# A four-layer cross-attention network: the first layer's work in another order, and unused matmuls in TensorE's waits

### Which function is being tuned?

```python
k_win = k[:, :, idx].reshape(B, H, hd, T, W)          # W = 16
v_win = v[:, :, idx].reshape(B, H, hd, T, W)
dots = jnp.einsum('bhdt,bhdtw->bhtw', qh, k_win) * scale
attn = jax.nn.softmax(dots, axis=-1)
out = jnp.einsum('bhtw,bhdtw->bhdt', attn, v_win)
...
x = x + _L0_xattn_ref(_layernorm(x, axis=-1), ctx_4096, ...)
x = x + _L0_ffn_ref(_layernorm(x, axis=-1), ...)      # 8 experts of rank 16, soft gates
x = x + _L1_xattn_ref(...);  x = x + _L1_ffn_ref(...) # 16 heads of 96, 4 experts
x = x + _L2_xattn_ref(...);  x = x + _L2_ffn_ref(...) # 32 heads of 128, dense + experts
x = x + _L3_xattn_ref(...);  x = x + _L3_ffn_ref(...) # 32 heads of 128, 4-bit weights
```

### What was edited?

The four weight chunks are split at other windows of the score loop: ScalarE after windows 3, 4, 9, 10 (before: 4 to 7), GpSimd after 4, 5, 10, 11 (before: 10 to 13). GpSimd starts its score products only after all rows are normalised. GpSimd subtracts the maximum from 6 of the 16 tiles instead of 10, and VectorE takes the other four after its second and third product. All 32 value products go through pair sums (before: 26, and 6 were added singly); the last pair is added by VectorE, in halves, and TensorE's last two additions go bank pair by bank pair, so that the first half can be evicted before the second is summed. The ring has seven buffers, the seventh in the two staging buffers. A function `keep_busy` issues fp32r matmuls of 128 x 512 of the identity with itself into a bank that nothing reads before it is overwritten; it is called at places where TensorE then waits for another engine.

```diff
@@ -78 +78 @@
-    RING = 6
+    RING = 7
...
-    direct = lambda p, w: w >= W0 - 2 or (p == 0 and w < 2)
...
+    LAST = 2 * W0 - 2
+    released = [("acc_mm", 2 * j + 4) if j % 2 == 0 else ("pair", j // 2 + 1) for j in range(LAST)]
@@ -224 +215 @@
         mx0, o = at("max_l0", [P, D], F32, work + 3 * slot_bytes)
         rec, o = at("rec_l0", [P, D], F32, o)
         assert o <= nc.sbuf_usable_end
-        prod_at = (work, work + slot_bytes, work + 2 * slot_bytes, ht_rest, v0_at, v0_at + slot_bytes)
+        prod_at = (work, work + slot_bytes, work + 2 * slot_bytes, ht_rest, v0_at, v0_at + slot_bytes, stage_at)
         prod_of = [at(f"pv_prod{s}", [P, 4, D], F32, prod_at[s])[0] for s in range(RING)]
         with nc.psum_tensor("ps_acc", [P, 4, 512], F32) as ps_acc:
@@ -379 +370 @@
                     last = pe.matmul(out, sl, mh, start=False, stop=(k == n - 1))
                 return last
+            def keep_busy(bank, count):
+                for k in range(count):
+                    pe.matmul(ps[bank][:, :], ident_r[:, :], ident_r[:, :].unsqueeze(1).to_broadcast([P, 4, P]),
+                              start=True, stop=True)
             def norm_T(phase, t):
                 pe.wait_ge(sem("ln_xn"), phase * T + t + 1)
@@ -440 +437 @@
                 pe.wait_ge(sem("dots_ev"), W0 + 2)
-                def add_products(j):
+                def add_products(j, banks=range(4)):
                     p, w = steps0[j]
-                    if direct(p, w):
-                        pe.wait_ge(sem("pv"), j + 1)
+                    if j < LAST:
+                        pe.wait_ge(sem("pair"), j // 2 + 1)
                     else:
-                        pe.wait_ge(sem("pair"), pair_no[j] + 1)
-                    for d in range(4):
+                        pe.wait_ge(sem("last_pair"), banks[0] // 2 + 1)
+                    for d in banks:
                         if j == W0:
                             pe.wait_ge(sem("acc_ev"), d + 1)
                         pe.matmul(ps_acc[:, d, :], ident[:, :], prod_of[j % RING][:, d, :], start=(w == 0),
-                                  stop=(w == W0 - 1), skip_group_check=True).then_inc(sem("acc_mm"), 1)
+                                  stop=(w == W0 - 2), skip_group_check=True).then_inc(sem("acc_mm"), 1)
                 def weight_sum(w):
                     pe.wait_ge(sem("e_exp"), w + 1)
@@ -465 +462 @@
                 pe.wait_ge(sem("small_in"), SMALL)
                 pe.wait_ge(sem("e_cast"), 1)
-                for j in added:
-                    if j == W0:
-                        for w in range(W0 // 2, W0):
-                            weight_sum(w)
+                keep_busy("kT", 12)
+                for w in range(6):
+                    weight_sum(w)
+                for j in range(0, LAST - 2, 2):
                     add_products(j)
-                    if j < W0 and added.index(j) < W0 // 2:
-                        weight_sum(added.index(j))
+                    if 6 + j // 2 < W0:
+                        weight_sum(6 + j // 2)
+                for half in range(2):
+                    for j in (LAST - 2, LAST):
+                        add_products(j, (2 * half, 2 * half + 1))
                 pe.wait_ge(sem("rec"), 1)
+                keep_busy("y", 12)
                 for t in range(T):
                     out(t)
+                keep_busy("qT", 8)
                 norm_T(1, 0)
                 norm_T(1, 1)
@@ -552 +554 @@
                 low_rank(3)
                 if f is None:
                     dense(1)
+                if not off:
+                    keep_busy("oT", 8 if index else 4)
                 norm_T(phase, 4)
                 norm_T(phase, 5)
                 for t in range(2 if f is None else 1, 4):
                     dense(t)
+                if not off:
+                    keep_busy("oT", 6)
                 for t in range(4, 6):
                     low_rank(t)
                     norm_T(phase, t + 2)
@@ -574 +580 @@
                     pe.wait_ge(sem("dense_add"), T)
                 for t in range(4):
                     expand(t)
+                if not off:
+                    keep_busy("kT", 3)
                 gates_T(1)
                 for t in range(4, T):
                     expand(t)
@@ -673 +681 @@
                 n0 = l.n0
                 qkh_of = lambda n: qkh[parity[0]]
                 parity = [0]
+                keep_busy("qT", 6)
                 for t in range(4):
                     norm_T(phase, t)
                 pe.wait_ge(sem("ctx_lo"), KD)
@@ -684 +693 @@
                 pe.wait_ge(sem("ln_lo"), phase * T)
                 scores(n0)
                 last_i = l.groups // 2 - 1
+                pe.wait_ge(sem("x_ff"), phase // 2 * T)
                 for i in range(0, l.groups // 2):
                     for s in range(2 * T):
                         n = i * (2 * T) + (n0 + s)
                         def full_step():
                             u = (s + 2) % (2 * T)
+                            if i == 0 and s == 0 and l.norm_eps is not None:
+                                keep_busy("y", 9)
                             project(n + 2, u % T, slots[u // T], i * 2 + (s + 2) // T)
                             transpose_qk(n + 1)
                             transpose_p(n)
@@ -729 +741 @@
                 project_out(l.end - 1, T - 1, slots[1], 0, spare=6)
             windowed_attention()
+            keep_busy("qT", 4)
             for t in range(2, 4):
                 norm_T(1, t)
             pe.wait_ge(sem("x_l0"), T)
@@ -811 +824 @@
                     return act.activation(out, dots[:, w, :], ACT.Exp, scale=float(HD) ** -0.5)
                 def first_weights(w):
-                    if w < 6:
-                        act.wait_ge(sem("e_sub"), w // 2 + 1)
+                    if 6 <= w < 12:
+                        act.wait_ge(sem("e_sub_pool"), w - 5)
                     else:
-                        act.wait_ge(sem("e_sub_pool"), w - 5)
+                        act.wait_ge(sem("e_sub"), (w if w < 6 else w - 6) // 2 + 1)
                     if w >= 3:
                         act.wait_ge(sem("pv"), w - 2)
                     exp_of(w, e_bank(w)[:, :]).then_inc(sem("e_ps"), 1)
@@ -826 +839 @@
                     copy(e_bank(W0 + w)[:, :], dots[:, w, :]).then_inc(sem("e_ps"), 1)
                 def acc_out(d):
-                    act.wait_ge(sem("acc_mm"), 4 * (added.index(W0) - 1) + d + 1)
+                    act.wait_ge(sem("acc_mm"), 2 * W0 - 4 + d + 1)
                     copy(o_bh[:, d, :], ps_acc[:, d, :]).then_inc(sem("acc_ev"), 1)
                 for w in range(W0):
@@ -834 +847 @@
                     if w == 2:
                         act.wait_ge(sem("small_in"), SMALL)
                         copy(ident_r[:, :], ident[:, :]).then_inc(sem("e_cast"), 1)
-                    if 4 <= w < 4 + KD:
-                        cut_experts(F0, w - 4)
+                    if w in (3, 4, 9, 10):
+                        cut_experts(F0, (3, 4, 9, 10).index(w))
                 for w in range(W0):
                     first_weights(w)
                 for w in range(W0):
-                    if w == 3:
+                    if w == 6:
                         for d in range(4):
                             acc_out(d)
                     second_weights(w)
@@ -1163 +1176 @@
             pool.wait_ge(sem("l0_ev"), T + 3)
             pool.wait_ge(sem("pads"), 2)
+            pool.wait_ge(sem("ln_xn"), T)
             for w in range(W0):
                 if w >= 2:
                     pool.wait_ge(sem("sum_mm"), 3 * (w - 2) + 3)
                 pool.tensor_tensor(qk_p[w % 2][:, :, :], q0[:, :, :], K0[:, 0:3, w:w + D], ALU.mult).then_inc(sem("prod_p"), 1)
-                if w >= W0 - KD - 2 and w < W0 - 2:
-                    cut_experts(F0, (w - W0 + KD + 2,))
+                if w in (4, 5, 10, 11):
+                    cut_experts(F0, ((4, 5, 10, 11).index(w),))
             pool.wait_ge(sem("max_l0"), W0 + 1)
-            for w in range(6, W0):
+            for w in range(6, 12):
                 sub(dots[:, w, :], dots[:, w, :], mx0[:, :]).then_inc(sem("e_sub_pool"), 1)
             def pair_sum(j):
                 pool.wait_ge(sem("pv"), j + 2)
-                even, odd = prod_of[j % RING], prod_of[j % RING + 1]
+                even, odd = prod_of[j % RING], prod_of[(j + 1) % RING]
                 pool.tensor_tensor(even[:, :, :], even[:, :, :], odd[:, :, :], ALU.add).then_inc(sem("pair"), 1)
             def over_sum(k):
@@ -1186 +1200 @@
                 oo = o_bh[:, 2 * k:2 * k + 2, :]
                 pool.tensor_tensor(oo, oo, rec[:, :].unsqueeze(1).to_broadcast([P, 2, D]), ALU.mult).then_inc(sem("o_first"), 1)
-            for j in pair_no:
+            for j in range(0, LAST, 2):
                 if j == W0 + 10:
                     over_sum(0)
                     over_sum(1)
@@ -1320 +1334 @@
                 running_max(W0 - 2)
```

(18 more changed lines are left out.)

### What does the profiler show before the change?

One profiled execution on the slowest core, in us unless ns is written; L12 is line 12 of the kernel. 1 busy time (PEld: TensorE's weight loads), 2 busy tenths in 40 slices (PEclk: granted clock), 3 DMA queues, 4 the chain that ended last, 5 costly groups with the idle time before them and its releaser, 6 DMA issues.

```text
span 2088.8 us, 31188 instructions
## 1 busy us (share of the span) xinstructions
PE 1988.0 (95%) x11616; PEld 1673.4 (80%) x11616; DVE 1435.1 (69%) x2819; ACT 781.8 (37%) x1583; POOL 584.7 (28%) x390
## 2 busy tenths in 40 slices
PE   6678889999988999999999999799999999999999
PEld 2123579999986888888888888699899999999987
DVE  6797357777765676767666676667667667667685
ACT  2141344334344444443444443333333333343333
POOL 3686221001012222322322223222312213222212
PEclk9898689999987999999999999999999999999999
DMA  4101111001011101101110101110101001010001
GB/s 139 43 0 21 37 38 33 28 17 29 3 34 36 43 26 33 49 28 34 44 36 24 41 14 36 36 36 24 36 24 36 26 26 44 16 44 26 20 7 41
DMA packets 29637, 68.36 MB, mean 33 GB/s; under 512 B 6129, under 2 KB 7281, under 8 KB 29489
## 3 DMA queue, kind: packets, MB, share of 16 engines
q1 hardware_dynamic: 28016, 63.74, 10.1%
q10 hardware_dynamic: 1472, 2.62, 0.4%
HBM read 59.99 MB, written 2.10 MB: 30 GB/s over the span
## 4 chain that ended last, share of the span: by engine, by line
PE 86%; DVE 5%; POOL 4%; issue 3%; ACT 1%; DMA 1%; SPq 0%; DVEq 0%; POOLq 0%; ACTq 0%
PE ps_y L377 7%; PE ps_y L379 7%; PE ps_y L378 7%; PE ps_q L377 7%; PE ps_q L378 7%; PE ps_q L379 7%; PE ps_s L628 6%; PE ps_kv L379 6%; PE ps_kv L378 6%; PE ps_kv L377 6%; PE ps_qT L613 3%; PE ps_acc L452 2%; PE ps_oT L377 2%; PE ps_oT L379 2%; PE ps_oT L378 2%
## 5 line engine op out<-in xcount | busy, mean ns | idle before, releaser
L1124 POOL TENSOR_TENSOR rnorm<-meansq,mhalf 128x5 f32<-128x5 f32 (+1 forms) x128 | 159.2, 1244 | 964.2 <-DVE meansq L1509 964.2
L1505 DVE TENSOR_REDUCE sumsq<-squares 128x5 f32<-128x640 f32 (+1 forms) x128 | 113.5, 887 | 289.3 <-ACT squares L923 289.3
L377 PE MATMUL ps_kv<-wqkv_hi,hT_hi 128*128 128x256 f32 (+1 forms) x1024 | 290.5, 284 | 5.7 <-DVE qk_hat L1524 5.7
L379 PE MATMUL ps_kv<-wqkv_hi,hT_lo 128*128 128x256 f32 (+1 forms) x1024 | 290.3, 283 | 0.0
L378 PE MATMUL ps_kv<-wqkv_lo,hT_hi 128*128 128x256 f32 (+1 forms) x1024 | 289.9, 283 | 0.0
L757 ACT ACTIVATE oT_hi<-ps_oT 128x512 fp32r<-128x512 f32 (+2 forms) x256 | 117.8, 460 | 442.5 <-PE ps_oT L379 441.4
L377 PE MATMUL ps_y<-wo_hi,oT_hi 128*128 128x512 f32 x608 | 253.4, 417 | 3.3 <-DVE oT_lo L1245 3.2
L377 PE MATMUL ps_q<-wqkv_hi,hT_hi 128*128 128x512 f32 (+1 forms) x640 | 247.6, 387 | 0.0
L379 PE MATMUL ps_q<-wqkv_hi,hT_lo 128*128 128x512 f32 (+1 forms) x640 | 245.9, 384 | 0.0
L378 PE MATMUL ps_q<-wqkv_lo,hT_hi 128*128 128x512 f32 (+1 forms) x640 | 245.9, 384 | 0.0
L379 PE MATMUL ps_y<-wo_hi,oT_lo 128*128 128x512 f32 x608 | 240.6, 396 | 0.0
(11 more groups left out here) (304 smaller groups left out, 4176.1 us busy)
## 6 DMA issues: line engine op xcount, KB each, us to landing
stage<-in_l_qkv SPq DMA_DIRECT2D x64, 384.0 KB, 3.0
stage<-in_l_o SPq DMA_DIRECT2D x36, 512.0 KB, 3.7
stage<-in_l_qkv SPq DMA_DIRECT2D x16, 288.0 KB, 2.8
v_by_head<-v_padded SPq DMA_DIRECT2D x32, 66.0 KB, 2.3
x<-in_x ACTq DMA_DIRECT2D x4, 512.0 KB, 8.6
ctxn<-in_ctx SPq DMA_DIRECT2D x4, 512.0 KB, 10.6
ctxT<-in_ctxT SPq DMA_DIRECT2D x1, 2048.0 KB, 8.0
out_x<-x SPq DMA_DIRECT2D x8, 256.0 KB, 2.0
```

The lines of the kernel that those rows point to most:

```text
L377: pe.matmul(out, sh, mh, start=(k == 0), stop=False)
L379: last = pe.matmul(out, sl, mh, start=False, stop=(k == n - 1))
L1124: pool.tensor_tensor(rs[:, 0:k], ms[:, 0:k], mhalf[:, 0:k], ALU.pow).then_inc(sem("rnorm"), 1)
L1505: dve.tensor_reduce(ss[:, 0:nq], sq[:, 0:nq * d].rearrange("p (h c) -> p h c", h=nq), AX.X, ALU.add)\
```

### How fast was the old version?

| | before |
|---|---|
| median of 3 runs | 2090.47 us (2087.32 to 2091.82) |
| the profiled execution's own time | 2090.76 us |
| its span in the profile | 2088.8 us |
| PE (TensorE matmul) busy | 1988.0 us, 95% |
| DVE (VectorE) busy | 1435.1 us, 69% |
| ACT (ScalarE) busy | 781.8 us, 37% |
| POOL (GpSimd) busy | 584.7 us, 28% |

### What did the forecast say?

Before about 230 us a chain through all engines was taken to bound the kernel, afterwards TensorE's work, except at borders where its clock falls. 15.6 + 10 + 2 + 20 + 3 - 3 = 48 us, shaded to 46: 2044 us, range 2024 to 2066.

### What happened to the run time?

Change in run time: -2.5%.

The changed kernel takes 2037.51 us (median of 4 runs, 2033.72 to 2037.74) against 2089.4 us before (4 runs, 2087.32 to 2091.82): a ratio of 0.9747, interval 0.973 to 0.9764. Predicted were 2044 us, 2024 to 2066.

A forecast was written before the change was run, and what follows sets the result against it.

The forecast's parts named there:

- GpSimd's later start: Score loop, first layer: GpSimd starting its products later gives VectorE perhaps 2 us.
- Waits in the score loop: Score loop: with the weight splits moved, VectorE's two standstills of 6.81 and 8.76 us both go, 15.6 us gained.
- End of the value stage: Behind GpSimd's last pair sum: two TensorE additions instead of four, tail 7 us instead of 16.76, 10 us gained.
- First border: First feed-forward: fillers hold TensorE's full clock instead of 0.50; about 14.5 us less new waits, 10 us counted.
- Second border: Second feed-forward: the same 10 us as at the first, if the fillers ahead hold the clock.
- Other borders and the cost of the fillers: Remaining borders give some 3 us; 102 fillers take 24 us, mostly inside waits, 3 us on the path.
- The way to the other side: Clock falls anyway, fillers at half speed on the path: 49 us against 28 gained, 2112 us; slower given 0.02.

### Why was the prediction right in the sum, and where its terms were off?

- **Main cause.** The kernel went from 2089.4 to 2037.51 us through two things that overlap only at the first border (the first feed-forward, between the first and the second attention): the first layer's new order, and the unused matmuls (fillers) that hold TensorE's clock there. With the fillers left out the changed kernel took 2052.2 us, with the fillers alone in the old kernel (and the wait for the feed-forward's rows that came with them) it took 2068.38; the order is worth 37.8 us of 2090.0, the fillers 21.4 of 2089.83. Of the order's gain the other windows for the weight splits are 15.6 us, GpSimd's later start 5.7 and the value stage 8.9, each measured in the trace of a kernel with that part alone put back; 7 more lie at the first border, where the fillers alone would have given them too.
- **Waits in the score loop, forecast 15.6 us: right.** VectorE stood still for 6.81 and 8.76 us because ScalarE's program had the third and fourth weight chunk ahead of a score tile. Putting the old splits back brought the waits back (6.82 and 8.84 us), 15.62 us of that stage, and 2055.02 us in all.
- **GpSimd's later start, forecast 2 us: it helped VectorE as forecast, the size was off.** With GpSimd's wait for the normalised rows alone taken out the kernel took 2044.39 us, 6.9 more, and projections and scores 5.67 us more. The 2 us were an allowance with no row of its own behind it. The last three normalisations together took 7.04 us beside GpSimd's products, where one alone takes 0.55, and they stood on the path to the score products; behind them VectorE waited 2.23 us more for TensorE, at a clock of 0.50.
- **End of the value stage, forecast 10 us: near in size, but by luck, as half of it came another way.** From the last maximum to the last division 107.13 us became 97.24. The forecast let GpSimd's last pair sum end as far behind the maximum as before, and put all of the gain on TensorE's additions behind it, 16.76 us before. That took the last pair but one for the last; only 12.37 us stood behind the last. In the traces the last pair itself ends 90.02 us behind the maximum and not 94.76, although there are two pairs more, since GpSimd waits 5.3 us for VectorE's products where it waited 16.1; and from there to the last division 7.22 us pass instead of 12.37. That is 4.74 and 5.15 us. With the old value stage put back alone that stage took 106.09 us and the kernel 2046.46. What the fewer additions, the halves and the fewer subtractions are worth each was not tried apart.
- **First border, forecast 10 us: 15.08.** The half clock (29.18 busy of 30 us at 0.50) was taken to be worth 14.5 us less 4.5 of new waits. It gained more, since those 30 us were not all: over the whole 80.83 us of the border the clock granted was 0.68, which makes about 51 us at half clock (an estimate). After the change it is 0.98 over the same stretch of 30 us, and from the last division to the first transposes of normalised rows, where the output matmuls now all run at full clock, 15.73 us became 13.61. In the old kernel the fillers alone gave 15.58 us there (80.83 to 65.25), so the fillers suffice for all of it; the clock granted there was 1.00 and TensorE was busy 13.4 us less, though it ran 36 matmuls more. Without fillers the new order still gave 7.06 us (to 73.77), at a granted clock of 0.81 over the whole border. Why the clock was higher there is not settled by these runs.
- **Second border, forecast 10 us: 2.75. This step failed.** The forecast gave this border (the second feed-forward) as much as the first, on the condition that the fillers hold the clock. They did not: the granted clock over the 30 us was 0.66, where before it was 0.50. Up to the experts' products the clock stayed up, and 15.99 us from the first normalised rows became 10.34. Then it fell, and the eight pairs of experts' products took 14.2 us, as long as before (14.3): 1.71 us a pair, where a pair at full clock took 0.86 (the same border of the old kernel with fillers alone). At that pace the eight would have taken about 7 us less, an estimate, and about 7 us are what the forecast lacks. Why the clock fell there, and what would have held it, stays open. In the five kernels with all fillers the whole border took 67.35 to 71.94 us (mean 69.7), in the two without 71.66 and 74.03 (mean 72.8), a gain of about 3 us. The last nine fillers of that border run on the path after the clock has fallen, 1.58 and 2.86 us; with these nine left out the clock came back later, the border was 0.5 us shorter and the kernel took 2035.65 us, no clear difference, so they give back about what they cost.
- **Other borders and the cost of the fillers, forecast 3 us gained and 3 lost: 2.5 gained.** The third and fourth attention are 1.51 us shorter each, the third border is 0.53 longer.

So the sum, 48 us forecast and 52.9 in the trace, came out near by luck: the 7 us missing at the second border were made good by 5 us at the first border, 5 in projections and scores and 2.5 at the other borders and attentions. The way to the other side that was named, a clock that falls all the same and fillers at half speed on the path, came true only in small, for nine matmuls at the second border.

### What carries over to other kernels?

Work of an engine that waits for a load can hold up what stands behind it in the same program; move it to where its data has surely come, and free staging buffers early. In a chain with a reduction at its end, count what stands behind the last input, and try fewer additions, and halves, so that the eviction can start in time. Unused matmuls in TensorE's waits gave 21 us here, most of it where they kept the clock up, but nine that came after it had fallen lay on the path at half speed; ask for each border whether the clock holds there, and don't carry the gain of one border over to the next.

### What did the runs show of the hardware?

- VectorE's normalisations (a tensor by two per-row scalars, 128 x 512, SBUF to SBUF) take 0.55 us alone; the three that met GpSimd's products took 7.04 us, while the two products took 6.47. The Trainium skill, "SBUF — State Buffer", section "Who interferes with whom", says that a VectorE instruction in a two-port mode and a GpSimd instruction need the same port pair, and that the one that comes second is blocked for the whole of the other. The trace agrees: 6.47 + 0.55 = 7.02 us, and the slowest normalisation of the kernel before took 3.53 us, about the length of a product (2.90 to 3.48 us).
- TensorE's clock fell at the second border while TensorE was shown busy nearly without a break (the changed kernel; behind the window its length, then the busy time and count of TensorE, its weight loads, VectorE, ScalarE and GpSimd, the granted clock, DMA share and GB/s):

```profile
564.00:574.00 10.00, 9.70 (x67) 8.21 (x67) 4.35 (x16) 6.63 (x14) 4.08 (x6) 1.00 0.30 93
574.00:584.00 10.00, 10.00 (x36) 5.39 (x33) 5.75 (x16) 3.21 (x7) 4.80 (x3) 0.66 0.44 133
584.00:594.00 10.00, 9.32 (x16) 4.02 (x15) 6.64 (x15) 4.00 (x5) 4.00 (x5) 0.50 0.26 80
```

Before the fall it ran short products of 68 columns, fillers and transposes, and the longest wait shown from 564 us on was 0.25 us. The float32 products of the experts began at 577.09 us; the granted clock was 1.00 from 576 to 577 us, 0.76 in the half microsecond after and 0.50 in the next. The Trainium skill, "TensorE: Matmul & The Clock Gate", section "HAM oscillation — how this bites in real kernels", puts the falls of the clock in another kernel down to waits for a DMA between groups of matmuls. At the first border that fits: waits were filled with matmuls, and the granted clock over the 30 us rose from 0.50 to 0.98. At the second it fell though TensorE was shown busy for 9.70 and 10.00 of 10 us, and here the measurement decides.
